# Scatter of the target term of a graph network's last layer, released third by third

## The edit

GpSimd's scatters move ahead of its wait for the stores of the tables. Each third of them waits for the `tab_ready` that also releases SyncE's stores of that third. The gather from `W1T` and those of the pass still wait for all the stores. The number and the form of the scatters are unchanged.

```diff
             def pass_gathers(p):
                 w, kd, pos = WIDTH[p], KIND[p], POS[p]
                 ring = G6 if p == 6 else G
+                if p == 6:
+
+                    pool.wait_ge(zeroed, 16 * TURNS)
+                    for k, (t0, m) in enumerate(thirds):
+                        pool.wait_ge(tab_ready[kd], 3 * pos + k + 1)
+                        for t in range(t0, t0 + m):
+                            nc.gpsimd.indirect_dma_start(STARTS, bass.IndirectOffsetOnAxis(start_i[0:NP, t:t + 1], 0),
+                                                         acc[0:NP, t, :], None).then_inc(starts_w, 16)
                 pool.wait_ge(tab_w[kd], 48 * (pos + 1) + (96 if p == 6 else 0))
                 if p == 6:
-
-                    pool.wait_ge(zeroed, 16 * TURNS)
-                    for t in range(NT):
-                        nc.gpsimd.indirect_dma_start(STARTS, bass.IndirectOffsetOnAxis(start_i[0:NP, t:t + 1], 0),
-                                                     acc[0:NP, t, :], None).then_inc(starts_w, 16)
                     nc.gpsimd.indirect_dma_start(midw[:, 64:128], None, W1T,
                                                  bass.IndirectOffsetOnAxis(midn[:], 0)).then_inc(mid_r, 16)
```

## The program it belongs to

```python
    d = gelu(layer_norm(x @ Wd1 + bd1, g1, b1)); d = gelu(layer_norm(d @ Wd2 + bd2, g2, b2))
    w1 = features @ W1
    w2 = features @ W2
    w3 = features @ W3
    logits = w1[target] - w2[source] + d
    seg_max = segment_max(logits, target)
    e = exp(logits - seg_max[target])
    a = e / segment_sum(e, target)[target]
    out = segment_sum(a * (w3[source] + d), target)
```

## Where the time went without the edit

| | |
|---|---|
| median of 3 runs | 4517.76 us (4512.73 to 4521.21) |
| the profiled execution's own time | 4520.09 us |
| its span in the trace | 4518.3 us |
| mean granted TensorE clock | 0.775 |
| busy, share of the span | PE 69%, DVE 72%, ACT 45%, POOL 67% |

### One profiled run, no edit

How to read it: one execution, slowest core, us unless ns; L and a number is a source line. 1 busy time by engine, 2 the same in 40 slices (tenths; PEclk the granted TensorE clock), 3 DMA queues, 4 the chain that set the end, 5 groups by cost and what they waited for, 6 DMA issues and landing times. The chain is left out here.

```text
span 4518.3 us, 69905 instructions
## 1 busy us (share of the span) xinstructions
PE 3134.3 (69%) x18007; PEld 2200.5 (49%) x18007; DVE 3232.4 (72%) x6085; ACT 2042.9 (45%) x2514; POOL 3014.7 (67%) x3124
## 2 busy tenths in 40 slices
PE   0567766776467666666639699999934777777772
PEld 0344433443244444343339588888723555555552
DVE  7577777777377777777763788888724888888886
ACT  1467767767367777777750011111101333333331
POOL 4677777777477777777620477777627777777773
PEclk9866666666666666666769899999956888888886
DMA  3444444444244444444300233333314666666663
GB/s 69 133 146 150 154 145 152 152 147 154 84 122 130 127 129 130 129 127 130 118 20 1 57 88 87 88 87 88 81 45 112 185 186 187 185 186 185 184 187 94
DMA packets 499106, 560.31 MB, mean 124 GB/s; under 512 B 246779, under 2 KB 341550, under 8 KB 498934
## 3 DMA queue, kind: packets, MB, share of 16 engines
q0 software_dynamic: 100512, 182.71, 17.0%
q10 hardware_dynamic: 122564, 231.70, 13.9%
q1 hardware_dynamic: 275986, 145.34, 11.9%
HBM read 291.15 MB, written 268.26 MB: 124 GB/s over the span
## 5 line engine op out<-in xcount | busy, mean ns | idle before, releaser
L693 POOL DMA_INDIRECT Rg<-table,idx x2156 | 2090.7, 970 | 979.5 <-issue 939.0
L1386 DVE TENSOR_TENSOR_SCAN Rg<-keep,Rg,PS 128x1024 f32<-128x1024 uint8 (+1 forms) x294 | 687.2, 2337 | 151.8 <-PE PS L759 140.7
L787 PE MATMUL PS<-ident,Rg 128*128 128x128 f32 (+1 forms) x2352 | 452.0, 351 | 410.9 <-DVE Rg L1386 410.9
L787 PEld LDWEIGHTS PS<-ident,Rg 128*128 128x128 f32 (+1 forms) x2352 | 375.1, 217 | 469.7 <-issue 469.7
L1404 DVE TENSOR_TENSOR Rg<-Rg,wq 128x1024 f32<-128x1024 f32 x196 | 240.4, 1226 | 407.2 <-DMA Rg<-table,idx 407.2
L762 PE MATMUL PS<-ident,Rg 128*128 128x128 f32 (+1 forms) x2156 | 405.7, 338 | 165.0 <-DVE Rg L1404 117.1
L762 PEld LDWEIGHTS PS<-ident,Rg 128*128 128x128 f32 (+1 forms) x2156 | 303.7, 167 | 437.6 <-issue 433.2
L693 POOL DMA_INDIRECT Z<-table128a,idx x392 | 369.8, 943 | 142.6 <-issue 130.2
L773 PE MATMUL PS<-rows,Z 125*128 125x192 bf16 x4900 | 427.9, 248 | 36.5 <-DVE Z L1557 36.5
L693 POOL DMA_INDIRECT Z<-table,idx x392 | 369.9, 944 | 119.4 <-issue 106.6
L773 PEld LDWEIGHTS PS<-rows,Z 125*128 125x128 bf16 x4900 | 405.1, 99 | 57.4 <-issue 56.7
(11 more groups left out here) (282 smaller groups left out, 5508.0 us busy)
## 6 DMA issues: line engine op xcount, KB each, us to landing
states<-Rg ACTq DMA_DIRECT2D x196, 512.0 KB
states<-Z ACTq DMA_DIRECT2D x98, 768.0 KB
keep<-keep_flags SPq DMA_DIRECT2D x294, 128.0 KB
Rg<-table,idx POOLq DMA_INDIRECT x2156, 2.6
w_at_starts<-rows SPq DMA_DIRECT2D x49, 512.0 KB, 4.0
encoded_attr<-Rg ACTq DMA_DIRECT2D x98, 256.0 KB
states<-Rg ACTq DMA_DIRECT2D x98, 256.0 KB
Z<-w_at_starts SPq DMA_DIRECT2D x196, 128.0 KB
```

Of the source, the lines that this page charges most:

```text
L693: nc.gpsimd.indirect_dma_start(ring[:, s, to, 0:w], None, table, bass.IndirectOffsetOnAxis(idx[:, s, k:k + 1], 0)).then_inc(gathered[p][s] ...
L787: last = nc.tensor.transpose(u_slot(p, s)[:, k * w:(k + 1) * w], i, ident[0:w, 0:w])
L1386: v.tensor_tensor_scan(SC[0:w, s, :], keep[0:w, s, :], t_slot(p, s).rearrange("p b e -> p (b e)")[0:w, :], SC[0:w, 1 - s, BATCH - 1:BATCH] ...
```

## Measured

New time over old: 0.9933, so faster.

The changed kernel takes 4486.74 us in the median against 4517.76 us before, ratio 0.9933 (95% interval 0.9917 to 0.9948): 31 us, or 0.7%, faster. Of its five executions four took 4484.35 to 4488.56 us; the fifth, a slow one of 8473.42 us whose cause is not known, is left out of the ratio. The profiled execution took 4484.35 us, span 4482.5 us.

The account below looks back on a forecast made before the run. GpSimd's queue was taken to bound the gap before the last pass, idle until the stores landed, then issuing 25 scatters. Sum: 4517.8 - 37 (scatters hidden) + 1.5 (stores later) = 4482 us, range 4475 to 4494.

Parts of the forecast that it names:

- The 37 us off the path: Gap before the last pass: with 25 scatters moved under the stores, the middle-row gather comes near 3389, not 3425.86, 37 us fewer.
- The stores as the new last event: GpSimd before the last pass: scatters end near 3386, about 3 us before stores land at 3388.5; stores still end the idle time.
- the reading of the busy share as room: DMA engines 3 tenths busy during the stores, so scatters fit beside them; stores land only 1 to 2 us later.
- The prediction's other bound: If packets take turns, 3125 more among 9375 lengthen the 40 us of stores by a third: 13 us back, about 4494 us.
- What starts the pass: After the last scatter, SyncE's first loads of the target term, which wait for all scatters, follow near 3390.
- the 35.5 us of the prediction: Whole kernel's net gain: 37 us saved less 1.5 us for later stores, from 4517.8 to 4482 us.

## Looking back

### Why the prediction was right in direction and size, and where a term was off

**Main cause.** Before the change GpSimd stood still for 77 us until the last store of a node table had landed, and only then issued 25 scatters of 1.48 us each, 37.1 us in which no other engine had work. After it the scatters run under the stores. The first gather of the last pass comes 78.5 us after the first store before the change and 45.3 us after it, and the kernel takes 4486.74 us in place of 4517.76 (ratio 0.9933, 0.9917 to 0.9948). That the scatters are the cause is shown by taking them away: without any scatter the first gather came at 41.3 us, 37.2 us earlier than before the change, and the kernel took 4471.62 us beside 4510.28 of the kernel before.

**The 37 us off the path: right.** The prediction took 25 scatters at 1.48 us from the trace and saw that they need only what VectorE has written by then. The first of them began at 3349.44 us, 1 us after VectorE's last copy of the first third (ended 3348.40), and none waited for a later third; they ended at 3386.28 (predicted 3386).

**The stores as the new last event: right, with one term too small.** The prediction had the scatters end about 3 us before the stores, and gave 1.5 us for the stores landing later, because the DMA engines were only 3 tenths busy. They landed 3.8 us later. The step that failed is the reading of the busy share as room: the share rose from 0.35 to 0.44 only, and still all but the first two stores took longer to issue. The share is a mean over sixteen engines: 0.35 of them is 5.6 engines' worth. In the trace of the kernel before, at least five packets of the stores were under way in 99% of the time from the first store packet to the last, and five 4-byte packets went with each store. With the scatters beside them it was 84% of the time, without any scatter 99% again, both counted up to where SyncE's loads begin on the same queue. This reads as if the stores kept five engines full and left the others idle, so that a low mean hid that there was little room; it is not shown, as the trace does not name the engine of a packet. Where the scatters began only as SyncE came to its sixth store, the sixth took 4.76 us (4.75 before the change) and the three after it 0.3, 0.3 and 0.9 us more than before. The prediction's other bound, 13 us if packets take turns one for one, was too dear: it counted a packet for each of 3125 rows, and the trace has 1200 packets for the 25 scatters, by which the same working gives 1200/9375 of 40 us, or 5.1 us. Scatter rows of 64 bytes in place of 256 left 1.4 of the 3.8 us with as many rows, so the price is not set by the number of rows alone; what bytes and packets each take of it stays open, as the short rows also made fewer packets, 800.

The Trainium skill says, in "DMA: Bandwidth & Descriptors", section "Queues, rings and completion order", that each DMA engine goes round robin between the queues that it has work for, a packet at a time. The traces agree that the scatters hold the stores up: 43.98 us of stores with scatters, 40.10 without. In the same page of the Trainium skill the section "Anatomy of one DMA — SWDGE (gpsimd) path" prices moved bytes at 436 GB/s; for 25 x 125 rows of 256 bytes, 0.8 MB, that is an estimate of 1.8 us. The measured 3.8 us is twice that, and decides.

**What starts the pass: right.** The prediction put SyncE's first load of the target term near 3390, so that it would not become the last thing waited for. It began at 3390.70, 3 us before the first gather.

**Both halves of the change count.** Waiting for the last third to be written, but for no store, put the first gather 54.6 us after the first store, for now the scatters ended last. Going by thirds, but each behind its own stores, put it at 56.4 us, for the last nine scatters stood behind the last store. Each alone saves 22 to 24 us of the 33; only both together let the stores end last.

**A loss in the first batch that did not stay.** TensorE's clock was granted lower in the first batch: 0.50 of full speed, or 1.2 GHz, over its last matmuls, where it was 1.00, or 2.4 GHz, before the change. Its last matmuls in the timeline of the kernel before, then of the changed one (start us, us):

```profile
3438.49 1.16 PE L948 MATMUL PS<-nident,Z 128*128 128x128 f32 x8 [1.57 <-DMA Z<-table,idx]
3439.58 1.58 PE L953 MATMUL PS<-ident,Z 128*64 128x128 f32 x16
```

```profile
3405.10 2.07 PE L951 MATMUL PS<-nident,Z 128*128 128x128 f32 x8 [3.37 <-DMA Z<-table,idx]
3407.10 2.88 PE L956 MATMUL PS<-ident,Z 128*64 128x128 f32 x16
```

The 16 matmuls take 2.88 us in place of 1.58, and the pause before the eight ahead of them was 3.37 us in place of 1.57. In all four experiments they took 2.88 us too, also after pauses of 2.0 and 2.1 us. In the fourth batch of the kernel before they took 2.88 us after a pause of 1.18 us, so the length of that one pause does not decide; why the clock stood higher in the first batch of that one trace was not tried. VectorE's first scan therefore begins 16.3 us after the first gather in place of 14.0. The 2.2 us do not reach the end: the pass goes at some 10 us a batch, much of it GpSimd's eight gathers of 1.25 us, the second scan stands 25.8 us after the first gather against 25.3, and from the first gather to the end of the program it is 4482.5 - 3393.76 = 1088.7 us against 4518.3 - 3427.16 = 1091.1. In the four experiments that stretch took 1089.8 to 1091.6 us, a spread of 1.8 us, so the difference of 2.4 us is little more than it varies by.

The sum by the traces is 37.1 us of scatters less 3.8 us of longer stores, 33.3 us; the median of the times moved by 31.0 us, and its interval, 23 to 37 us, holds both this and the 35.5 us of the prediction.

### What to carry to other kernels

Where an idle time on a queue ends with a DMA, ask for each instruction behind it which data it needs: here 25 scatters stood behind nine stores that they had nothing to do with, and moving them ahead took 33 of 37 us off. Release them in the pieces in which the data come, since a single late release gave back 9 us. Then price what now overlaps by the lengthening of the one that ends last, not by the busy share of the DMA engines: that share is a mean over sixteen, and at 35% busy the overlap still cost 3.8 us.

### What the hardware showed that was not expected

Scatters with as many rows, but rows of a quarter of the bytes, held the stores beside them up much less, though the DMA engines' busy share hardly tells the two apart: 0.44 of 43.98 us with rows of 256 bytes and 0.45 of 41.58 us with rows of 64, that is 19.4 and 18.7 us of all engines, while the stores took 2.4 us less with the short rows. At least five packets of the stores were under way in 84% of the time with the long rows, in 92% with the short ones and in 99% without scatters. What the longer rows hold up other than the engines' own time is open.
